# Group norm and attention on eight cores: norm weights applied to the input instead of the weights, and the head, filler steps and end rearranged

## The diff under test

`gn_w` and `gn_b` are no longer multiplied into the weights. Scale and shift of every channel take them in (`slope`, `shift`), and x goes through one multiply and add. The weights have one scale for Q, K, V and the projection each instead of one for each row, applied while the transposed block is split from its PSUM bank; so rows are transposed unscaled, as items ("w", ...) in the list of head fillers. Vectors are loaded as rows (gn_rows, bias_rows) and turned on TensorE. Moments come from bn_stats and bn_aggr on VectorE, for image 1 in the head. x is normalised and split in halves of 512 columns. Loop fillers take three steps each as a rule. A row maximum over two PSUM banks that are not neighbours takes its first half one step earlier. The end is reordered. Core of the diff:

```diff
-HEAD_FILLERS = v_items(0, 0, 7) + qk_items(0, 0) + v_items(0, 7, 8) + qk_items(0, 1)[:1]
+V_BLOCKS = w_items("v", range(8, 12))
+QK_BLOCKS = w_items("qk", (4, 0, 5, 1, 6, 2, 7, 3))
+P_BLOCKS = w_items("p", range(12, 16))
+V0, QK00 = v_items(0, 0, 8), qk_items(0, 0)
+HEAD_FILLERS = (V_BLOCKS + V0[0:4] + QK_BLOCKS[0:2] + V0[4:5] + QK_BLOCKS[2:4] + V0[5:6] + QK_BLOCKS[4:6]
+                + V0[6:7] + QK_BLOCKS[6:8] + V0[7:8] + QK00[0:1] + P_BLOCKS[0:1] + QK00[1:2] + P_BLOCKS[1:2]
+                + QK00[2:3] + P_BLOCKS[2:3] + QK00[3:4] + P_BLOCKS[3:4] + qk_items(0, 1)[:1])
 LOOP_FILLERS = [
-    spread(qk_items(0, 1)[1:], 0, [3, 3, 4])
-    + spread(qk_items(0, 2), 10, [3, 4, 4, 3])
-    + spread(qk_items(0, 3) + v_items(1, 0, 5), 24, [3, 2])
-    + spread(qk_items(1, 0) + v_items(1, 5, 8), 47, [3, 2, 3, 2, 2, 2, 3]),
+    spread(qk_items(0, 1)[1:], 0, [2, 2, 3])
+    + spread(qk_items(0, 2) + qk_items(0, 3) + v_items(1, 0, 5), 7, [3])
+    + spread(qk_items(1, 0) + v_items(1, 5, 8), 46, [3, 2, 3, 2, 3, 2, 3]),
...
+            def w_turned(item, bank):              # tensor: rows as loaded
+                for kc in range(KC):
+                    ins = nc.tensor.transpose(bank[:, kc * P:(kc + 1) * P], src[:, kc * P:(kc + 1) * P], id32[:])
+                ins.then_inc(filler_psum, 1)
...
             last = IMAGES * STEPS
+            drained, = DRAIN_FILLERS
+            pe.wait_ge(y_done, NUMBER[drained])
+            filler(drained, 0, 8)
+            outputs_transposed(IMAGES * 16 - 2, last - 1)
             weighted_sum(last - 4)
-            transposes(last - 1)
+            transposes(last - 1, IMAGES * 16 - 1)
             weighted_sum(last - 3)
-            outputs_transposed(IMAGES * 16 - 2)
+            filler(drained, 8, 12)
             weighted_sum(last - 2)
-            for item in DRAIN_FILLERS:
-                pe.wait_ge(y_done, NUMBER[item])
-                filler(item)
             weighted_sum(last - 1)
...
-            for m, item in enumerate(TAIL_FILLERS):
-                filler(item, 0, 9, TAIL_BANKS[m])
-                if m == 1:
-                    outputs_transposed(IMAGES * 16 - 1)
+            filler(TAIL_FILLERS[0], 0, 9, TAIL_BANKS[0])
+            outputs_transposed(IMAGES * 16 - 1, last)
+            filler(TAIL_FILLERS[1], 0, 9, TAIL_BANKS[1])
             pe.wait_ge(at_done, IMAGES * 16)
-            for m, item in enumerate(TAIL_FILLERS):
-                filler(item, 9, 12, TAIL_BANKS[m])
+            for m in range(2):
+                filler(TAIL_FILLERS[m], 9, 12, TAIL_BANKS[m])
+            for m in range(2, 4):
+                filler(TAIL_FILLERS[m], 0, 12, TAIL_BANKS[m])
...
+            def w_sums(kind):                      # scalar
+                act.wait_ge(w_loaded[kind], 32)
+                for m in range(kind * 4, kind * 4 + 4):
+                    ins = nc.scalar.activation(unused[m], wn[:, wn_at(m), :], ACT.Abs,
+                                               accum_out=row_sum[:, m:m + 1])
+                ins.then_inc(w_summed, 1)
+            def w_parts_hi(item, bank):
+                nc.scalar.activation(W[:, HI, :, c * P:(c + 1) * P], bank.rearrange("p (k c) -> p k c", c=P),
+                                     ACT.Identity, scale=w_scale[:, k:k + 1]).then_inc(w_hi, 1)
...
-            def sum_pass(X, stage, kc):
-                ins = nc.scalar.activation(XN[:, X, HI, kc, :], xc[:, kc, :],
-                                           ACT.Square if stage else ACT.Identity,
-                                           bias=ngm[:, kc:kc + 1] if stage else 0.0,
-                                           accum_out=sums[:, stage, kc:kc + 1])
+            def normalised_hi_from_x(k):
+                nc.scalar.activation(XN[:, 0, HI, kc, cols], xc[:, kc, cols], ACT.Identity, bias=shift[:, kc:kc + 1],
+                                     scale=slope[:, kc:kc + 1]).then_inc(xh_done, 1)
...
+            def w_parts_lo(item, bank):            # vector
+                v.scalar_tensor_tensor(W[:, LO, :, cols], bank.rearrange("p (k c) -> p k c", c=P),
+                                       w_scale[:, k:k + 1], W[:, HI, :, cols], ALU.mult, ALU.subtract) \
+                    .then_inc(y_done, 1)
+            def half_moments(X, kc, half):
+                chain.later(v.bn_stats(halves[:, kc, 6 * half:6 * half + 6],
+                                       xc[:, kc, half * HALF:(half + 1) * HALF]))
+            def slopes():
+                chain(v.tensor_tensor(slope[:], ny[:], gws[:, 0, :], ALU.mult))
+                chain(v.tensor_tensor(shift[:], ngm[:], slope[:], ALU.mult))
+                v.tensor_tensor(shift[:], shift[:], gws[:, 1, :], ALU.add).then_inc(norm_ready, 1)
+            def first_half_max(n):
+                dve.wait_ge(s_done, n)
+                chain.later(v.tensor_reduce(hmax[:, 0:1], SC[:, banks_of(n)[0], :], AX.X, ALU.max, negate=True))
...
             outputs_parts(IMAGES * 16 - 2)         # gpsimd, after the loop
+            outputs_parts(IMAGES * 16 - 1)
             for n in range(IMAGES * STEPS, IMAGES * STEPS + 6):
                 if n in BIAS_AT:
                     residual_with_bias(BIAS_AT[n])
             for item in DRAIN_FILLERS:
                 residual_with_bias(PROJ_ORDER.index(item) + SLOTS)
-            outputs_parts(IMAGES * 16 - 1)
```

More of the change, by code:

```diff
@@ L62, in qk_items, with w_items @@
     return [("qk", b, pair, n) for n in range(4)]
+def w_items(kind, ms):
+    return [("w", kind, m, 0) for m in ms]
 def v_items(b, first, last):
@@ L122, with head_bank, user_of_bank_ahead @@
 NUMBER = {item: F for F, item in enumerate(FILLERS)}
-QKV_BEFORE = [sum(f[0] != "proj" for f in FILLERS[:F]) for F in range(len(FILLERS) + 1)]
+QKV_BEFORE = [sum(f[0] in ("qk", "v") for f in FILLERS[:F]) for F in range(len(FILLERS) + 1)]
+W_BEFORE = [sum(f[0] == "w" for f in FILLERS[:F]) for F in range(len(FILLERS) + 1)]
+def head_bank(F):
+    if FILLERS[F][0] == "w":
+        return "SC", W_BEFORE[F] % 4
+    return "FB" if QKV_BEFORE[F] % 2 == 0 else "TO", 0
+def user_of_bank_ahead(F):
+    return max((G for G in range(F) if head_bank(G) == head_bank(F)), default=-1)
 def portion(b, i):
@@ L163, in banks_of, with wraps @@
     return 2 * n % SCORE_BANKS, (2 * n + 1) % SCORE_BANKS
+def wraps(n):
+    first, second = banks_of(n)
+    return first > second
 def tile_of(b, i):
@@ L218, in bass_groupnorm_attention_kernel @@
         sscale = sb("sscale", [P, 1], F32)
[L219 to L223, removed]
+        gn_rows = sb("gn_rows", [8, P], F32)
+        bias_rows = sb("bias_rows", [16, P], F32)
+        vecs = sb("vecs", [P, 24], F32)
+        gws = sb("gws", [P, 2, KC], F32)
+        row_sum = sb("row_sum", [P, 16], F32)
+        halves = sb("halves", [P, KC, 12], F32)
+        moments = sb("moments", [P, KC, 2], F32)
+        offset = sb("offset", [P, KC], F32)
+        spread2 = sb("spread2", [P, KC], F32)
         ngm = sb("ngm", [P, KC], F32)
-        rs = sb("rs", [P, KC], F32)
+        slope = sb("slope", [P, KC], F32)
+        shift = sb("shift", [P, KC], F32)
         hv = sb("hv", [P, KC], F32)
@@ L363, in qk_part, with part_of, wn_at, scale_of @@
             return QK[:, (pair + 3) % PAIRS, n // 2, part, (n % 2) * HALF:(n % 2 + 1) * HALF]
+        def part_of(k):
+            kc, half = k % KC, k // KC
+            return kc, slice(half * HALF, (half + 1) * HALF)
+        def wn_at(m):
+            return (m + 4) % 12
+        def scale_of(m):
+            return (2, 3, 1, 4)[m // 4]
+        def w_of(m):
+            return (Wqkv, m) if m < 12 else (Wp, m - 12)
         def scores_of(n):
@@ L479, in group_average, with tops_to_row, tops_to_all @@
                 pe.wait_ge(stat_in, X * 2 + stage + 1)
-                nc.tensor.matmul(MEANS, gavg[:], sums[:, stage, :], start=True, stop=True) \
+                nc.tensor.matmul(MEANS, gavg[:], spread2[:] if stage else moments[:, :, 0], start=True, stop=True) \
                     .then_inc(stat_out, 1)
+            def tops_to_row(stage):
+                pe.wait_ge(tops, stage + 1)
+                wait(pe, tops_read, stage)
+                n = TOP_COLUMNS[stage]
+                nc.tensor.transpose(TOPS_TURNED[0:n], top_in[:, 0:n], id32[:]).then_inc(tops_turned, 1)
+            def tops_to_all(stage):
+                pe.wait_ge(tops_spread, stage + 1)
+                n = TOP_COLUMNS[stage]
+                nc.tensor.matmul(TOPS_WIDE[:, 0:n], ones[0:n, :], topd[0:n, 0:n], start=True, stop=True) \
+                    .then_inc(tops_wide, 1)
             def half_scores(n, half):
@@ L543, in weighted_sum, with outputs_transposed @@
                 last.then_inc(av_tile, 1)
-            def outputs_transposed(count):
+            def outputs_transposed(count, tiles_before):
                 pe.wait_ge(on_done, count + 1)
                 wait(pe, at_read, count)
-                wait(pe, tl_done, min(4 * count + 8, IMAGES * STEPS))
+                wait(pe, tl_done, tiles_before)
```

(185 more changed lines are left out.)

536 lines of the change are left out of this document (251 added, 285 removed).

## What the kernel has to compute

```python
xg = xf.reshape(b, N_GROUPS, -1)                       # x: (16, 512, 32, 32), 32 groups
mean, var = xg.mean(axis=-1), xg.var(axis=-1)
xn = ((xg - mean) * rsqrt(var + EPS)).reshape(b, c, t)  # t = 1024
xn = xn * gn_w[:, None] + gn_b[:, None]
qkv = einsum('oc,bct->bot', qkv_w, xn) + qkv_b[:, None] # qkv_w: (1536, 512)
q, k, v = split(qkv.reshape(b * 8, 192, t), 3, axis=1)  # 8 heads of 64 rows
weight = softmax(einsum('bct,bcs->bts', q * scale, k * scale), axis=-1)
a = einsum('bts,bcs->bct', weight, v)
hh = einsum('oc,bct->bot', proj_w, a.reshape(b, c, t)) + proj_b[:, None]
out = xf + hh
```

## Baseline

| | before |
|---|---|
| time, median of 3 | 509.26 us (507.76 to 510.98) |
| the profiled execution | 508.48 us, span 506.7 us |
| spans of the cores | 500.5 to 506.7 us |
| PE / DVE / ACT / POOL busy | 85% / 73% / 76% / 68% |
| first weighted V item begins | 45.15 us |
| first scores begin | 92.75 us |
| last store | out at the end of the span |

### Its profile

How to read it: one execution, slowest core, us unless ns; L and a number is a source line. 1 busy time by engine, 2 the same in 40 slices (tenths; PEclk the granted TensorE clock), 3 DMA queues, 4 the chain that set the end, 5 groups by cost and what they waited for, 6 DMA issues and landing times.

```text
span 506.7 us, 12801 instructions; the slowest of 8 cores (500.5 to 506.7 us)
## 1 busy us (share of the span) xinstructions
PE 432.0 (85%) x5005; PEld 250.0 (49%) x5005; DVE 370.5 (73%) x664; ACT 384.0 (76%) x596; POOL 346.5 (68%) x311
## 2 busy tenths in 40 slices
PE   0025799778888899999999999999999999999885
PEld 0021355335554555556565655655565565555552
DVE  1399777757689977787787788878787877687612
ACT  2553726699988999888988889998898889778700
POOL 1074764656689998768787778776777677576812
PEclk9996999999999999999999999999999999999999
DMA  8942500077677798687888897886899889999963
GB/s 201 226 118 89 155 2 1 5 138 130 128 134 125 97 135 147 125 146 111 145 133 127 125 157 126 130 142 121 143 137 148 135 179 170 188 193 193 205 162 132
DMA packets 211131, 68.47 MB, mean 135 GB/s; under 512 B 203648, under 2 KB 203648, under 8 KB 211072
## 3 DMA queue, kind: packets, MB, share of 16 engines
q1 hardware_dynamic: 208912, 67.65, 73.8%
q10 hardware_dynamic: 2160, 0.01, 0.3%
HBM read 13.12 MB, written 4.19 MB: 34 GB/s over the span
## 4 chain that ended last, share of the span: by engine, by line
PE 51%; DVE 21%; ACT 8%; DMA 7%; POOL 6%; issue 4%; SPq 2%; DVEq 0%; POOLq 0%; ACTq 0%
PE FB L473 18%; PE AV L541 13%; PE SC L491 13%; PE TO L518 5%; POOL PHL L1106 3%; DMA QK<-in_L_conv_qkv_w_dram 3%; DVE hmax L944 3%; ACT Pr L699 3%; DMA out_dram<-xres 2%; DVE nmax L946 2%; PE TO L551 2%; DMA xres<-in_x_dram 1%; DVE QK L835 1%; DVE Wqkv L844 1%; DVE xc L911 1%
## 5 line engine op out<-in xcount | busy, mean ns | idle before, releaser
L1106 POOL TENSOR_TENSOR PHL<-Pr,PHL 128x768 f16<-128x768 f32 x128 | 210.2, 1646 | 67.2 <-ACT PHL L710 66.7
L699 ACT ACTIVATE Pr<-SC,nbias,sscale 128x1024 f32<-128x1024 f32 (+1 forms) x154 | 160.2, 1057 | 44.3 <-DVE nbias L947 36.2
L941 DVE TENSOR_REDUCE nmax<-SC 128x1 f32<-128x1024 f32 x102 | 124.5, 1220 | 22.3 <-PE SC L491 20.9
L710 ACT ACTIVATE PHL<-Pr 128x768 f16<-128x768 f32 x128 | 107.9, 843 | 4.1
L491 PE MATMUL SC<-QK 64*128 64x512 f16 x768 | 105.6, 379 | 1.9 <-ACT Pr L699 1.2
L541 PEld LDWEIGHTS AV<-V,PTD 128*128 128x128 f16 x2304 | 87.0, 98 | 32.3 <-issue 1.7
L473 PE MATMUL FB<-XN,Wqkv 128*128 128x512 f16 x360 | 91.1, 379 | 2.5 <-DVE yf L933 1.9
L541 PE MATMUL AV<-V,PTD 128*128 128x65 f16 (+1 forms) x2304 | 90.6, 193 | 2.9 <-DMA PTD<-PHL 1.5
L953 DVE TENSOR_TENSOR PTE<-TO,PTE 128x256 f16<-128x256 f32 x128 | 53.8, 420 | 42.7 <-ACT PTE L716 41.7
L518 PE MATMUL TO<-id,Pr 128*128 128x128 f32 x256 | 53.3, 290 | 13.9 <-DVE PTE L953 7.2
L518 PEld LDWEIGHTS TO<-id,Pr 128*128 128x128 f32 x256 | 27.1, 140 | 56.0 <-issue 51.4
(11 more groups left out here) (113 smaller groups left out, 472.9 us busy)
## 6 DMA issues: line engine op xcount, KB each, us to landing
xc<-in_x_dram SPq DMA_DIRECT2D x8, 512.0 KB, 6.9
xres<-in_x_dram SPq DMA_DIRECT2D x16, 256.0 KB, 4.0
out_dram<-xres SPq DMA_DIRECT2D x16, 256.0 KB, 3.9
QK<-in_L_conv_qkv_w_dram SPq DMA_DIRECT2D x6, 512.0 KB, 17.6
PTD<-PHL SPq DMA_TRANSPOSE x128, 3.9
PTD<-in_L_conv_proj_w_dram SPq DMA_DIRECT2D x1, 1024.0 KB, 21.6
V<-in_L_conv_gn_w_dram SPq DMA_DIRECT2D x1, 256.0 KB, 9.6
V<-in_L_conv_gn_b_dram SPq DMA_DIRECT2D x1, 256.0 KB, 11.2
```

Source lines behind the costliest of these rows:

```text
L699: ins = nc.scalar.activation(Pr[:, n % 2, cols], banks, ACT.Exp, bias=nbias[:, n % 4:n % 4 + 1], scale=sscale[:, 0:1])
L710: nc.scalar.activation(PHL[:, n % NPHL, HI], Pr[:, n % 2, 0:DC], ACT.Copy).then_inc(ph_done, 1)
L941: chain(v.tensor_reduce(nmax[:, q:q + 1], parts[0][1], AX.X, ALU.max, negate=True))
L1106: v.tensor_tensor(PHL[:, n % NPHL, LO], Pr[:, n % 2, 0:DC], PHL[:, n % NPHL, HI], ALU.subtract).then_inc(pl_done, 1)
```

## Timing with the edit

The edit saved 8.0% of the run time.

The changed kernel takes 468.3 us (median; before 508.5 us on the same chip), a ratio of 0.920 [0.913, 0.927]: about 41 us less, where 20 were forecast, and below the range. One of its four runs had a lower granted clock on one die (0.82 to 0.88) and counts in the median but not in the ratio, and since in all seven runs of the kernel before on the chip of the last two experiments some cores had 0.94 or less, those two are also compared by the spans of dies at full clock.

A forecast was written before the change was run, and what follows sets the result against it. The prediction took serial preparation, then TensorE, to bound the head, and ScalarE early and TensorE from 200 us on the loop: 509.3 - 15.5 (head) - 3 (loop) - 2 (end), about 489 us, range 481 to 498.

The forecast's parts named there:

- The start of the first V item: Head: weights without multiplications and V's rows loaded first bring the first V item from 45.15 to 28.5 us.
- From the first V item to the loop: Head, TensorE-bound: items 36 us, transposes 6, cold clock and hand-overs about 6; first scores near 77 us, 15.5 less.
- The loop: TensorE nearly full from 200 us on, and that stays; only early does ScalarE bind; 3 us less counted.
- The row maximum: Loop: the earlier half maximum shortens a ScalarE wait that TensorE mostly doesn't feel; nothing counted.
- The statistics passes: Early loop: eight passes of about 1.15 us leave ScalarE; TensorE regains 2 to 4 us, 3 counted.
- The end: End: GpSimd splits the last outputs before the late residual's addition, but 18 more matmuls stand behind; 2 us less.
- The strongest rival: Late Q and K scales crowd the head, three-step items starve first steps; about 515 us; slower by over 1%: 0.02.

The follow-up runs named there:

- the last two experiments: Kernel before without its eight statistics passes in the loop: ratio 0.973 [0.969, 0.977]; kernel before with V's bound diagonals moved after the parts: 0.980 [0.971, 0.988].
- two other variants of the changed kernel: Changed kernel with the loads of before, and with the spacing of before for image 0's fillers: 464.6 and 463.9 us; ratios 0.914 and 0.913.
- three variants of it: Changed kernel with, of before, the row maximum (472.7 us), the loads in front of V's rows (464.6 us), or image 0's filler spacing (463.9 us).

## Review

### Why the prediction was wrong: direction right, head sized short, loop missed

The main cause of the 41 us is that TensorE, whose work stayed the same (432.0 and 429.6 us busy), waits less for VectorE and ScalarE. Of the 42.8 us between the two profiled spans the head gives 24.5 us (19.3 of them before the first V item), mostly since VectorE's serial preparation of the first item became shorter, and the loop 18.6 us, mostly since one VectorE instruction no longer waits for GpSimd and the statistics passes are gone from ScalarE; on the slowest core the end gives nothing (0.3 us more).

**The start of the first V item: mechanism right, 2.7 us short.** The forecast was 28.5 us, it was 25.81, where the kernel before had 45.15. The pieces came in the forecast order and each somewhat earlier: the slopes were done at 19.2 us (21 forecast), V's scale at 22.1 (25); ScalarE's first parts of x, which the forecast did not name, ended within 0.1 us of V's scale. In the kernel before VectorE did everything between the landing of V's rows (21.8 us) and the item, one thing after the other. In its chain of waits:

```profile
29.59 2.69 DVE QK L835 x4
32.28 4.70 DVE xc L911 x4
36.98 0.14 DVE V L876
37.11 5.59 DVE V L878 x4
42.70 2.40 DVE Wqkv L844 x4
```

These are row scales, x, diagonals and low parts; norm products and bounds stand before them. Of these pieces only the low parts are still on the path after. With the diagonals alone moved out of this chain the first V item came at 39.26 us, 5.9 us earlier. The landing is the small part: with the loads of before in the changed kernel (two broadcasts of the norm vectors ahead of V's rows, and these in one piece), V's rows landed at 19.5 us instead of 14.3 and 16.6, and the item came 3.1 us later. From the first use of V's rows to the item the kernel before took 23.3 to 23.5 us on all eight cores, the changed kernel with the loads of before 9.1 to 9.5. So about 14 of the 19.3 us are the shorter preparation and about 3 the loads. The remaining 2.4 lie between the landings in those two traces, 21.8 and 19.5 us; in the kernel before it came at 19.5 to 21.8 us, by core. Of the 14 us only the diagonals' share, 5.7 us, was tested by itself.

**From the first V item to the loop: a term mis-sized.** The prediction counted 36 us of items, 6 us of transposes and 6 us for the clock and hand-overs, 48.5 us together. It took 42.4 us (47.6 before). The busy time in that stretch, before and then after (start and end, length, busy us of PE, PEld, DVE, ACT and POOL, granted clock, DMA):

```profile
45.20:92.70 47.50, 42.19 (x207) 20.58 (x207) 35.48 (x66) 26.12 (x65) 25.36 (x20) 0.97 0.20 56
```

```profile
25.80:68.20 42.40, 41.62 (x212) 21.76 (x212) 33.23 (x74) 20.94 (x43) 20.36 (x19) 0.96 0.31 93
```

TensorE idles 0.8 us after, 5.3 before. The first item took 4.28 us, at a mean granted clock of 0.64, a mix of its two levels, after TensorE had idled 4.6 us; from its end on the clock was 1.00. So the clock and the hand-overs cost about 2.5 us together, and 6 was 3.5 too many. That the hand-overs are hidden by the weight blocks, which lie between the items and have four banks of their own, is argued and not tested. Items in a row also cost less than the 2.76 us of one such row: the chain of waits has them at 2.59 us each, since each overlaps the end of the one ahead, which makes 2.2 us over 13 items.

**The loop: the failed step.** The prediction took TensorE as "nearly full from 200 us on" from its busy share, counted 3 us for the statistics and nothing for the row maximum, whose wait TensorE was said mostly not to feel. The loop won 18.6 us.

- The row maximum is the largest piece. Every fifth step needs two half maxima combined; a two-operand minimum of one number per partition took 0.82 us at the median and up to 1.37, as it waited for a running GpSimd instruction. Put into the kernel before alone, a reduction of the two columns in its place (0.154 us) took 10 us off (ratio 0.980 [0.977, 0.983]). With the old row maximum put back into the changed kernel, the loop's trace lost 11.6 us and the time 6.5 us (8 to 9 us against two other variants of the changed kernel timed with it); image 1, steps 64 to 127, was back at 187.1 us (186.3 before, 181.5 after). The other part of the new row maximum, the first half one step earlier, is hardly worth more than the 1.8 us between 11.6 and 9.8, the loop's gain from the reduction alone; it wasn't run alone, so its share stays open. In image 1, where nothing else of the loop differs, the changed kernel takes 177.6 us on cores 0 to 3 and 181.5 on the slowest core, the reduction alone 179.5 in the median and 179.3 on the slowest. How much the minimum costs depends on what else binds: in steps 0 to 28 the reduction gave 0.4 us in the kernel before, where ScalarE's statistics passes lay, and 3.0 us came back with the old row maximum in the changed kernel, where they are gone.
- The statistics passes had the right sign and too small a size. Without them the kernel before took 80.2 us for steps 0 to 28 instead of 86.4, 6.2 us where 3 were counted; over the loop 4.6 on the slowest core and 6.1 in the median over the cores. The prediction looked at one stretch with 6 us of idle TensorE, but steps 0 to 28 had 14.5.
- The even portions of three steps do little: with the old ones image 0 took 1.4 us more and the time was no longer.
- Image 0's 13.8 us are thus nearly accounted for: 6.0 came back with the old row maximum, 6.2 went with the passes, 1.4 came back with the old portions. The three were measured in different kernels, so that they add up is no proof.

Why the profile misled: a wait that recurs every fifth step hardly shows in TensorE's busy share. In image 1 the share was 97% (180.5 of 186.3 us) and rose to 99%. With the reduction alone image 1 lost 7.0 us, more than the 5.8 us that TensorE had idled: with the same matmuls its busy time fell too, to 178.3 us, so the busy figure had held a part of the wait. In the single steps it was plain, about 4.1 us for a step with two banks and 2.3 for the next, 6.4 together, where two other steps took 5.4 (2.7 each). And the list of the loop's instruction groups had the sign (busy us, mean ns): a mean of 737 ns for a 128x1 operation, beside 214 ns for the one behind it.

```profile
L946 DVE TENSOR_TENSOR nmax<-hmax 128x1 f32<-128x1 f32 x26 | 19.2, 737 | 0.9
```

**The end: 2 us forecast, none on the slowest core, 1.5 to 2.7 on cores 0 to 3.** The forecast was that the last outputs need no longer wait for a late residual. GpSimd does split them at 452.6 us, well ahead of the end. From the bias of the last step to the end cores 0 to 3 took 24.2 to 24.3 us, where they had taken 25.7 to 26.9; over the eight cores the median went from 26.4 to 24.7 us. The size fits there, but that wait alone is not the reason: TensorE's wait for the split, 2.2 us on the slowest core before, was 0.7 us on core 0 and 0.2 on core 3. On the slowest core after, the gain was eaten up by other waits, and the end took 29.6 us. Rows of that core, and the last one of core 0 in the same execution:

```profile
439.37 1.90 PE L526 MATMUL FB<-XN,Wp 128*128 128x512 f16 x8 [1.99 <-DVE xres L1046]
447.43 0.70 PE L608 MATMUL AV<-V,PTD 128*128 128x65 f16 x18 [1.91 <-DMA PTD<-PHL]
448.16 3.45 PE L526 MATMUL SC<-XN,Wp 128*128 128x512 f16 x9
...
440.76 2.10 PE L526 MATMUL SC<-XN,Wp 128*128 128x512 f16 x9
```

TensorE waited 2.0 us for VectorE's result and 2.4 us for DMA transposes of numerators, together 4.4 us (core 0: 0.5), and then an item of nine matmuls took 3.45 us at a mean granted clock of 0.60, a mix of its two levels, where core 0 had 2.10 us. These are nearly all of the 5.4 us between the two cores. Why the transfers were later on that core is open. On the slowest cores of the changed kernel and three variants of it the end took 24.2 to 29.6 us, which varies by more than the 2 us that were forecast.

**The strongest rival** (a crowded head, and three-step items that starve the first steps) didn't happen: the first scores came 24.6 us earlier, and steps 0 to 28 took 79.0 us.

### What to carry to other kernels

Look for tiny instructions with a long mean and a wide spread of durations: a 128x1 operation at 0.8 us waits for something, and a form with one operand may take the wait away, here for 2% of the time with one line. Where an engine that bounds a loop shows 97% busy, compare the lengths of single steps, not its busy share; a stall every few steps is plainer there. Look at all cores before a step of a forecast is called wrong: the slowest one can hide a gain that the others have. In a head, follow the chain of waits for runs of one engine, and ask of each piece whether what comes next needs it; what it doesn't need can go behind it.

### What the runs showed of the hardware

A VectorE instruction with two operands in SBUF waited for a GpSimd instruction in flight, and its record shows the wait as its own duration: 128x1 took 0.159 to 1.371 us, and the 19 of the 26 that took 0.27 us or more each end within 0.03 us of a GpSimd instruction that was running when they began. The reduction of one 128x2 operand took 0.154 to 0.158 us. The Trainium skill, "SBUF — State Buffer", section "SBUF: two separate sides", calls the port pair that both engines share an exclusive lock, which a VectorE operation with two SBUF inputs and a GpSimd operation that reads SBUF take in turn, each for its whole length; the minima and the reductions here agree.

The same was seen where VectorE has one SBUF tensor and a scalar for each partition: a 128x128 float32 product took 1.14 to 2.16 us while GpSimd's instructions ran. Once the four were moved, one took 1.145 us, and ended 0.1 us behind a GpSimd instruction that was running; the median, 0.274 us, is of those that ran with GpSimd idle. The same section of that page names VectorE operations in a two-port mode as the other kind that takes the lock. Which mode this instruction ran in no trace here shows.
